# Block-diagonal products on TensorE cut into row halves: 64x32 weights with 64 moving columns

**Trace summary.** How to read it: one execution, slowest core, us unless ns; L and a number is a source line. 1 busy time by engine, 2 the same in 40 slices (tenths; PEclk the granted TensorE clock), 3 DMA queues, 4 the chain that set the end, 5 groups by cost and what they waited for, 6 DMA issues and landing times. The chain is left out here.

```text
span 692.1 us, 19213 instructions
## 1 busy us (share of the span) xinstructions
PE 660.1 (95%) x7678; PEld 548.9 (79%) x7678; DVE 543.7 (79%) x1245; ACT 494.6 (71%) x1163; POOL 158.9 (23%) x285
## 2 busy tenths in 40 slices
PE   6999989999999999999999999999999999999795
PEld 6767758788888888888888888888788888888673
DVE  0624959979797889979797979798898979796963
ACT  3854748868686878787796968686778778695650
POOL 6002013040504032222223040504122222212300
PEclk9999999999999999999999999999999999999998
DMA  8987976564644637282726363554628273716021
GB/s 240 366 264 202 260 214 161 171 176 137 173 150 132 190 89 234 62 254 68 211 86 180 117 176 135 160 162 126 196 64 250 69 200 108 204 31 181 2 74 65
DMA packets 72089, 109.69 MB, mean 158 GB/s; under 512 B 13492, under 2 KB 39172, under 8 KB 69952
## 3 DMA queue, kind: packets, MB, share of 16 engines
q1 hardware_dynamic: 62944, 84.45, 40.3%
q0 software_dynamic: 9056, 24.01, 13.3%
HBM read 40.26 MB, written 20.97 MB: 88 GB/s over the span
## 5 line engine op out<-in xcount | busy, mean ns | idle before, releaser
L424 POOL DMA_DIRECT2D arena<-arena x105 | 64.0, 617 | 344.2 <-DVE arena L1315 307.4
L724 PE MATMUL Wp<-hi,w_hi 128*128 128x512 f32 x256 | 100.6, 393 | 5.3 <-issue 2.4
L1231 DVE SCALAR_TENSOR_TENSOR lo<-Wp,par,hi 128x128 fp32r<-128x128 f32 x240 | 65.8, 343 | 48.6 <-ACT hi L928 48.6
L967 ACT ACTIVATE arena<-Wp,bias,par 128x128 f32<-128x128 f32 x240 | 88.0, 456 | 20.4 <-PE Wp L535 19.9
L724 PE MATMUL Wp<-lo,w_hi 128*128 128x512 f32 x256 | 100.4, 392 | 0.0
L724 PE MATMUL Wp<-hi,w_lo 128*128 128x512 f32 x256 | 100.1, 391 | 0.0
L535 PE MATMUL Wp<-hi,w_hi 128*128 128x512 f32 x240 | 95.1, 396 | 0.0
L535 PE MATMUL Wp<-hi,w_lo 128*128 128x512 f32 x240 | 93.5, 390 | 0.0
L535 PE MATMUL Wp<-lo,w_hi 128*128 128x512 f32 x240 | 93.5, 389 | 0.0
L1078 ACT ACTIVATE arena<-Gp 128x512 f32<-128x512 f32 x64 | 38.2, 597 | 68.5 <-PE Gp L752 68.5
L1249 DVE SCALAR_TENSOR_TENSOR lo<-arena,par,hi 128x128 fp32r<-128x128 f32 x248 | 69.5, 347 | 18.2 <-ACT hi L998 18.0
(11 more groups left out here) (131 smaller groups left out, 1136.2 us busy)
## 6 DMA issues: line engine op xcount, KB each, us to landing
arena<-in_x_dram SPq DMA_DIRECT2D x16, 1024.0 KB, 7.1
out_dram<-arena SPq DMA_DIRECT2D x62, 256.0 KB, 3.5
arena<-arena SPq DMA_DIRECT2D x247, 64.0 KB, 2.5
arena<-in_L_cond_W_dec_dram SPq DMA_DIRECT2D x64, 240.0 KB, 5.6
arena<-arena POOLq DMA_DIRECT2D x217, 64.0 KB, 2.7
arena<-kp POOLq DMA_DIRECT2D x34, 256.0 KB, 5.4
arena<-kp SPq DMA_DIRECT2D x30, 256.0 KB, 4.0
u_scratch<-arena SPq DMA_DIRECT2D x4, 1024.0 KB, 7.2
```

The source lines that it names most:

```text
L424: pool.dma_start(group(kq, q, k), group(kn, k, q)).then_inc(k_moved_pool, 16)
L724: last = pe.matmul(w_bank(m), a[1][:, i, m * P:(m + 1) * P], b[:, i, :], start=(i == 0 and n == 0), stop=(i == KT - 1 and n == 2))
L967: last = act.activation(kn_v[:, m, q, :], w_bank(m)[:, q * N:(q + 1) * N], ACT.Identity, bias=bias[:, 0, m:m + 1], scale=factor(t + 1, DK, ...
L1231: last = dve.scalar_tensor_tensor(out=lo[:, i, c], in0=w_bank(i)[:, c], scalar=factor(n, SK, i, q), in1=hi[:, i, c].bitcast(f32), op0=ALU. ...
```

**Timings so far.**

- median of three runs: 691.81 us (690.77 to 692.76)
- profiled execution, own time: 693.9 us, span 692.1 us
- PE busy (matmuls): 660.1 us, 95% of the span
- PEld busy (weight loads): 548.9 us, 79%
- DVE busy: 543.7 us, 79%
- ACT busy: 494.6 us, 71%
- POOL busy: 158.9 us, 23%
- granted TensorE clock: 0.995 of full speed

**Task.**

```python
kx = modulated_linear(x, s, k_aff_w, k_aff_b, k_w, k_b)      # per batch modulated weights
kx = kx.reshape(B, N, H, D)                                  # 64, 128, 16, 32
q = k = v = kx
scores = jnp.einsum('bnhd,bnjd->bnhj', q, k) / math.sqrt(D)  # 16 x 16 per token
A = jax.nn.softmax(scores, axis=-1)
out = jnp.einsum('bnhj,bnjd->bnhd', A, v).reshape(B, N, F)
x = x + modulated_linear(out, s, o_aff_w, o_aff_b, o_w, o_b)
# second layer: weights of rank 30 per batch
param = jnp.einsum('bik,kj->bij', (mu @ W_dec + b_dec).reshape(B, 513, 30), V)
x = x + jnp.einsum('bsd,bde->bse', x, param[:, :-1, :]) + param[:, -1, :][:, None, :]
```

**Change tried.** Each product of 128 rows by 32 columns with 128 moving columns becomes two products of 64 rows by 32 columns with 64 moving columns: rows 0 to 63 with the two batches (or blocks) that they hold, and rows 64 to 127 with the other two. The two halves of a product go to two PSUM banks, so a pair of banks (G) is filled together; both banks of a pair are awaited before its first product, and both are complete only at the end of the pair. The views of `p_diag` and `aq` and the waits of the readers follow that order.

```diff
--- before.py
+++ after.py
@@ -99,12 +99,12 @@
         bds = k_diag.rearrange("p (c m) -> p c m", c=Q)
         bdp = p_diag.rearrange("p (c m) -> p c m", c=Q)
         bd_scores = k_diag.rearrange("p (q g c e) -> p q g c e", q=Q, g=GG, c=4)
-        bd_probs = p_diag.rearrange("p (c g q e) -> p c g q e", c=Q, g=GG, q=Q)
+        bd_probs = p_diag.rearrange("p (c G a g q e) -> p c G a g q e", c=Q, G=2, a=2, g=GG // 2, q=2)
         kn_v = kn.rearrange("p (q m n) -> p m q n", m=KT, q=Q)
 
         kq_v = kq.rearrange("p (h c n) -> p h c n", h=H, n=2)
         v_v = vt.rearrange("p (g q d) -> p g q d", g=GG, q=Q)
-        aq_v = aq.rearrange("p (h c n) -> p h c n", h=H, n=2)
+        aq_v = aq.rearrange("p (h g a c n) -> p a h g c n", h=H, g=GG, a=2, c=2)
         an_v = an.rearrange("p (q m n) -> p m q n", m=KT, q=Q)
         yb_v = yb.rearrange("p (q f) -> p q f", q=Q)
         xtok_v = xtok.rearrange("p (q f) -> p q f", q=Q)
@@ -636,19 +636,24 @@
                         pe.wait_ge(k_placed_pool, 32 * t)
                     else:
                         pe.wait_ge(k0_placed, 64)
-                    for j in range(4):
-                        if later(t):
-                            y_there(pe, t - 2, j)
-                        elif prev:
-                            pe.wait_ge(act_aq, 4 * (t - 1) + j + 1)
-                        else:
-                            pe.wait_ge(dve_u, 16)
-                        for g in range(4 * j, 4 * j + 4):
+                    for G in range(2):
+                        for j in (2 * G, 2 * G + 1):
+                            if later(t):
+                                y_there(pe, t - 2, j)
+                            elif prev:
+                                pe.wait_ge(act_aq, 4 * (t - 1) + j + 1)
+                            else:
+                                pe.wait_ge(dve_u, 16)
+                        for g in range(8):
                             for c in range(4):
-                                last = pe.matmul(g_bank(j)[32 * c:32 * (c + 1), (g % 4) * P:(g % 4 + 1) * P],
-                                                 kp[:, g, c, :], bd_scores[:, :, g, c, :],
-                                                 start=True, stop=True)
-                        last.then_inc(pe_s, 1)
+                                for h in range(2):
+                                    p = slice(64 * h, 64 * (h + 1))
+                                    last = pe.matmul(g_bank(2 * G + h)[32 * c:32 * (c + 1), 64 * g:64 * (g + 1)],
+                                                     kp[p, 8 * G + g, c, :],
+                                                     bd_scores[p, 2 * h:2 * (h + 1), 8 * G + g, c, :],
+                                                     start=True, stop=True)
+                                    if (g, c) == (7, 3):
+                                        last.then_inc(pe_s, 1)
 
                     for j in range(4):
                         if nxt:
@@ -743,15 +748,19 @@
                 if cur:
 
                     pe.wait_ge(act_v, 4 * (t + 1))
-                    for j in range(4):
-                        if j % 2 == 0:
-                            pe.wait_ge(dve_bp, 2 * t + j // 2 + 1)
-                            pe.wait_ge(act_bp, 2 * t + j // 2 + 1)
-                        for g in range(4 * j, 4 * j + 4):
+                    for G in range(2):
+                        pe.wait_ge(dve_bp, 2 * t + G + 1)
+                        pe.wait_ge(act_bp, 2 * t + G + 1)
+                        for g in range(8):
                             for q in range(Q):
-                                last = pe.matmul(g_bank(j)[32 * q:32 * (q + 1), (g % 4) * P:(g % 4 + 1) * P],
-                                                 v_v[:, g, q, :], bd_probs[:, :, g, q, :], start=True, stop=True)
-                        last.then_inc(pe_pv, 1)
+                                for h in range(2):
+                                    p = slice(64 * h, 64 * (h + 1))
+                                    last = pe.matmul(g_bank(2 * G + h)[32 * q:32 * (q + 1), 64 * g:64 * (g + 1)],
+                                                     v_v[p, 8 * G + g, q, :],
+                                                     bd_probs[p, 2 * h:2 * (h + 1), G, q // 2, g, q % 2, :],
+                                                     start=True, stop=True)
+                                    if (g, q) == (7, Q - 1):
+                                        last.then_inc(pe_pv, 1)
                 if not prev:
                     transpose_u(1, range(4, 8))
                 if t + 2 < T:
@@ -1074,9 +1083,10 @@
                     else:
                         act.wait_ge(pe_an, 4)
                     for j in range(4):
-                        act.wait_ge(pe_pv, 4 * t + j + 1)
-                        act.activation(aq_v[:, :, 16 * j:16 * (j + 1), :],
-                                       g_bank(j).rearrange("p (c h n) -> p h c n", c=16, h=H), ACT.Copy)\
+                        act.wait_ge(pe_pv, 4 * t + j // 2 * 2 + 2)
+                        g = 8 * (j // 2)
+                        act.activation(aq_v[:, j % 2, :, g:g + 8, :, :],
+                                       g_bank(j).rearrange("p (g c h n) -> p h g c n", g=8, c=2, h=H), ACT.Copy)\
                             .then_inc(act_aq, 1)
                 ahead = t + 2 < T
                 if ahead:
@@ -1236,7 +1246,7 @@
 
                 def row_maxima(j):
 
-                    dve.wait_ge(pe_s, 4 * t + j + 1)
+                    dve.wait_ge(pe_s, 4 * t + j // 2 * 2 + 2)
                     dve.tensor_reduce(rmax[:, 16 * j:16 * (j + 1)],
                                       g_bank(j).rearrange("p (a h n) -> p a n h", h=H, n=2), axis=AX.X, op=ALU.max)\
                         .then_inc(dve_max, 1)
```

**Predicted.** TensorE, busy 95% of the span, was taken as the bound. Scores and P times V each save 1.45 us a step, less 0.4 to 0.8 us for bank waits: net 2.3 us over some 15 steps, 35 us, so 657 us, range 641 to 683.

**Effect.** Run time went up by 17.7%.

The kernel became slower: 813.19 and 816.88 us, against a median of 692.28 us before; the ratio is 1.177, with a 95% interval of 1.171 to 1.184. Two more runs, 831.35 and 837.51 us, were slow ones at a lower granted clock, and the ratio leaves them out. The forecast was 657 us. The profiled execution took 813.19 us and spans 811.4 us.

What follows compares the result with a forecast made beforehand.

Steps and rivals of the forecast that it cites:

- a record can start more often than every 27 ns: Score and P times V stages: quarter-work records start under 27 ns apart; setup loads showed under 9 ns.
- a stage of 256 records at 2.0 us: Scores and P times V: each stage's loads fall from about 3.4 us to 2.0 us, saving 1.45 us a stage.
- Instruction supply: Rival in both stages: bursts of 256 records start no faster, say 15 ns each, 3.8 us a stage, 707 us; slower 0.10.
- halves that run in turn: Same slower case, other cause: the two row halves run in turn, also 15 ns a record, 707 us; slower 0.10.
- Row halves do overlap: Both stages: the two row halves run at once; eight tiles at once would give 1.7 us a stage.
- coarser waits by pairs of banks: Scores: first half needs two banks emptied instead of one, second half both others; gives back 0.4 to 0.8 us a step.
- forecast of 35 us: Whole kernel: net gain of 2.3 us a step in some 15 full steps, 35 us.
- pass all of its 1.45 us a stage on: P times V: its saved 1.45 us is passed on, since transposes, z and y wait for TensorE in turn.
- 2.3 us off a step: Each full step: net saving of both stages after the give-back for bank waits, 2.3 us.

**Why the prediction was wrong.**

**The main cause.** The change doubles TensorE's instructions in each of two bursts a step, and they do not arrive that fast. TensorE's idle time that ended with nothing but the next instruction ("issue") went from 4.1 us to 103 us: 57.3 us ahead of the scores, 29.5 us ahead of P times V, 10.3 us ahead of z (the first product of the second layer), 6 us elsewhere. Of this, 101 us are in 41 gaps that end 1.2 to 1.6 us after a 16 KB transfer of instructions has ended. Splitting the old products by columns alone, which has the same number of instructions, the old work for the array and no row halves, took 796.62 us against 693.59 us, a ratio of 1.149 of the change's 1.177.

**Step that failed: "a record can start more often than every 27 ns".** The prediction took that from sixteen loads of the setup that started inside 0.24 us, and set a stage of 256 records at 2.0 us. Measured with its waits for instructions, a stage of scores took 7.0 us and one of P times V 4.9 us, where both took 3.7 us before. The short spacing holds for 195 records in a row, which ran at 10 ns each, and in one stage even for all 256; then the gap caught the transposes behind that stage. It does not hold on average over a stage of 256 matmuls and 256 loads, which are two blocks of instructions. Sixteen products with their loads are 32 of the 256 instructions of a block: a sample shorter than the unit in which instructions arrive says nothing about their supply. Three kernels with 256 records a stage show that it is the block that has to last. A stage's busy time and its idle time of "issue" (the total, divided by the 16 stages) came to

| records of the stage | ns a record between gaps | scores, us | P times V, us |
|---|---|---|---|
| 64 rows, 64 columns (the change) | 10 | 7.0 | 4.9 |
| 128 rows, 64 columns | 14 | 7.5 | 5.3 |
| 128 rows, 128 columns, each product made twice | 27 | 8.7 | 7.4 |

Records of a quarter of the work, at 10 ns instead of 27, made a stage of scores 20% shorter than whole ones made twice. The kernel before had 128 records of 27 ns, 3.5 us a stage, and 0.9 us of "issue" in a single score stage.

The Trainium skill describes this mechanism on its page "Runtime: NRT & Kernel Launch", section "Instruction fetch mechanics": instructions are refilled in 16 KiB blocks of 256. The traces agree, with transfers of 16.3 KB and gaps 254 records apart. The page of the Trainium skill also says that the refill is hidden, because the sequencer dispatches more slowly than the memory fills; here the measurement decides against it, with gaps of up to 5.0 us.

**The rival had the right mechanism and too small a size.** "Instruction supply" stood, beside halves that run in turn, as the way to a slower kernel, priced at 15 ns a record, 3.8 us a stage and 707 us. Measured over whole stages it was 27 ns a record in the scores (7.0 us over 256) and 19 ns in P times V, and two further terms were missing. The first is the clock: behind a gap of 2.7 us the 16 transposes took 2.93 us at a mean granted clock of 0.66, between the two levels of 1.2 and 2.4 GHz, where they had taken 1.97 us at 1.00; the records of the three kinds of transposes together lasted 26 us longer. The second is that the missing block also catches what stands behind the burst: z took 15 us more, 11 us of it idle time.

**What was right.** Row halves do overlap, though not fully: full rows with 64 columns started 14 ns apart and row halves 10 ns apart, where 7 ns would be twice as fast. A gap-free stage of them loaded over 2.60 us instead of 3.43 us; the prediction had 2.0 us, so it took a record at 8 ns and this term was too small even without gaps. The prediction gave back 0.4 to 0.8 us a step for the coarser waits by pairs of banks; by themselves they took 12 us in the whole kernel, a ratio of 1.018, about 0.8 us a step.

**Where the gain would have gone.** That the forecast of 35 us was too high even with instructions at hand is an estimate, which no run shows: a gap-free stage of matmuls took 2.76 us instead of 3.70 us, 0.94 us less in two stages of 15 steps, 28 us, less the 12 us of the coarser waits, so some 16 us. And part of that would have met another wait. With half of the products left out, which brings the instructions back to the old number, P times V fell to 1.51 us a stage and gave 33 us, yet the whole kernel gained only 1.4% (683.05 us against 693.59 us). TensorE then waited 18 us for the transfers that place K block-diagonally for the scores, and 12 us still for instructions, and the transposes behind the scores took 16 us more, mostly at a lower clock. The prediction had P times V pass all of its 1.45 us a stage on and did not follow these transfers. The trace before shows how near they were, in its timeline and in its list of transfers (the last number is the median time to landing):

```profile
331.14 0.98 POOL L431 DMA_DIRECT2D arena<-kp  x2 [4.14 <-DVE kp L1310]
```

```profile
arena<-kp POOLq DMA_DIRECT2D x34, 256.0 KB, 5.4
```

The score stage that needs them starts at 338.74. In the 15 steps that have them, the last one landed 0.3 to 1.8 us before that stage, 1.2 us in the median, and the prediction took 2.3 us off a step.

**What stays open.** The gaps in the scores are twice those in P times V (57.3 against 29.5 us). During the score stage at 346.8 us data transfers kept the queues 90% busy, and the blocks of instructions move through the same 16 engines. The instruction transfers took no longer in the scores' gaps (0.96 against 1.07 us in the median), but they started later: 0.3 us after the gap began, against 0.6 us before it began in P times V. What delays their start was not tried, nor whether less other traffic would help.

**What to carry to other kernels.**

Before a product is cut into smaller ones, count the instructions of the burst, not only the work. Here a block of 256 TensorE instructions that lasted 3.5 us was followed nearly in time in one stage and by 1.2 us of gaps a stage in the other; one that lasted 1.3 us brought gaps of 2 to 3 us in the mean, and then a lower clock on the work behind it. Leaving out products with zeros did not pay here, because the number of instructions grew with it. A rate read from a few records is a rate of the array, not of the supply. Two signs told here that the supply was short: gaps of "issue" that stayed when the same number of instructions did other work, and more traffic on the instruction queue, with a transfer that ended 1.2 to 1.6 us before each gap did.

**What the runs showed of the hardware.**

The number of instructions had a price in time: 256 matmuls with their loads, two blocks, took 7.0 us in a score stage with records of 10 ns and 7.5 us with records of 14 ns, and 4.9 and 5.3 us in a stage of P times V, waits for other engines left out. The mean granted clock was 0.929 with 103 us of idle time of "issue" in the changed kernel, 0.957 with 82 us in the full rows split by columns, and 0.996 with 26 us in the products made twice, whose records fill most of that time. That idle time alone does not set it: with half of the products left out the clock was 0.961 at 18 us of "issue". And f32 products with 64x32 weights, in two row halves and four column groups, started 10 ns apart, so that a stage of 256 took 2.76 us at a granted clock of 1.00, where half of the old stage's 3.70 us would be 1.85 us; what sets the 10 ns was not tried.
